# Projection bias as a matmul, eviction by ScalarE, and a new order of two queues in the first layer norm of a windowed-attention tower

### What is the reference?

```python
h = _L0_tok_ref(x, ...)                      # attention; ends in  out @ w2.T + b2
h = concatenate([cls_tok, h], axis=1)        # 4 x 3137 rows of 64
h = h + _L0_attn_ref(_layernorm(h), ...)     # linear attention, through gram matrices
h = h + _L0_ffn_ref(_layernorm(h), ...)      # 8 experts, the best 2 of each row
```

### What does the change do?

The bias row gets an fp16 copy `b2_h`, with the rest of the rounding in row 32, and `project` begins with one matmul that adds it for the whole block. `keep` moves the projected rows from PSUM straight to `res` and signals `h_ready`; statistics and normalise read them there, and `ln1` is gone. The order and lags of the queues change: ScalarE runs keep(s), high1(s - 3), turned1(s - 4); VectorE runs moments1(s - 2), stats1(s - 1), epsilon1(s - 2), normal1(s - 3); GpSimd's lags grow by one. The order of TensorE's queue stays.

```diff
@@ -77,6 +77,7 @@
         w1_l = sb("w1_l", [P, E * HID], F16)
         f2_h = sb("f2_h", [P, E * NM, C], F16)
         f2_l = sb("f2_l", [P, E * NM, C], F16)
+        b2_h = sb("b2_h", [P, C], F16)
         fb2_sb = sb("fb2_sb", [P, E * C], F16)
         one_rows = sb("one_rows", [P, P], F16)
 
@@ -454,11 +455,10 @@
 
             attn_steps([(take_tokens, 1), (low_part, 5), (normalise, 4), (shift, 3), (expert_low, 11)], None)
 
-            blocks_of(pool, [(lambda r, u, w, nt: ln_rstd(pool, r + 1, u, w, nt), 1),
-                             (lambda r, u, w, nt: ln_low(pool, r + 1, u, w, nt), 2)])
-
-
-            pool.wait_ge(S["kept"], G1 + 1)
+            blocks_of(pool, [(lambda r, u, w, nt: ln_rstd(pool, r + 1, u, w, nt), 2),
+                             (lambda r, u, w, nt: ln_low(pool, r + 1, u, w, nt), 3)])
+
+
             pool.wait_ge(S["mB"], MB)
 
             def constant(r, u, w, nt):
@@ -564,12 +564,13 @@
                 nc.scalar.activation(dst[:, :], src, ACT.Copy).then_inc(S["ends_copied"], 1)
 
             def keep(r, u, w, nt):
-                act.wait_ge(S["h_ready"], r + 1)
+                act.wait_ge(S["h_done"], r + 1)
                 if w == P:
-                    ins = nc.scalar.activation(res[:, bass.ds(r * NT, NT), :], h2[u][:, :, :], ACT.Copy)
+                    dst, n = res[:, bass.ds(r * NT, NT), :], P
                 else:
-                    ins = nc.scalar.activation(res_t[0:TAIL, :, :], h2[u][0:TAIL, :, :], ACT.Copy)
-                ins.then_inc(S["kept"], 1)
+                    dst, n = res_t[0:TAIL, :, :], TAIL
+                src = ps_h[u][0:n, 0:nt * C].rearrange("p (t c) -> p t c", c=C)
+                nc.scalar.activation(dst, src, ACT.Copy).then_inc(S["h_ready"], 1)
 
             def high1(r, u, w, nt):
                 if past(r, 2):
@@ -585,7 +586,7 @@
                     ins = nc.scalar.activation(x1t_t[:, 0:B * TW].rearrange("p (t n) -> p t n", n=TW),
                                                src.rearrange("p (t n) -> p t n", n=P)[:, :, 0:TW], ACT.Copy)
                 ins.then_inc(S["t_copied"], 1)
-            blocks_of(act, [(turned1, 3), (high1, 2), (keep, 0)])
+            blocks_of(act, [(keep, 0), (high1, 3), (turned1, 4)])
 
             def high(r, u, w, nt):
                 if past(r, 2):
@@ -642,6 +643,10 @@
             dve.wait_ge(S["zeroed"], 2)
             dve.wait_ge(S["vb_done"], 1)
             nc.vector.tensor_tensor(b2_bc[:, :], bank(7)[:, 0:C], b2_bc[:, :], ALU.add).then_inc(S["vb_ready"], 1)
+            dve.wait_ge(S["vb_ready"], 1)
+            nc.vector.tensor_copy(b2_h[:, :], b2_bc[:, :]).then_inc(S["vb_ready"], 1)
+            dve.wait_ge(S["vb_ready"], 2)
+            nc.vector.tensor_tensor(b2_h[32:33, :], b2_bc[32:33, :], b2_h[32:33, :], ALU.subtract).then_inc(S["vb_ready"], 1)
 
             def scores(g, u):
 
@@ -718,28 +723,18 @@
             attn_steps([(sums, 4), (scores, 3), (q_low, 2), (reciprocals, 4), (maxima, 3), (k_low, 2), (v_low, 5), (o_low, 7),
                         (turn, 4), (pairs, 5), (expert_low, 11)], None)
 
-            dve.wait_ge(S["vb_ready"], 1)
             dve.wait_ge(S["late"], 3 * 16)
 
-            def ln1(r, u, w, nt):
-                dve.wait_ge(S["h_done"], r + 1)
-                if past(r, 2):
-                    dve.wait_ge(S["kept"], r - 1)
-                    dve.wait_ge(S["lnorm"], r - 1)
-                n = min(w, P if w == P else TAIL)
-                src = ps_h[u][0:n, 0:nt * C].rearrange("p (t c) -> p t c", c=C)
-                rows = h2[u][0:w, 0:nt, :]
-                if w != P:
-                    nc.vector.tensor_copy(rows[n:w], res_t[n:w, :, :]).then_inc(S["cls_in"], 1)
-                    dve.wait_ge(S["cls_in"], 1)
-                nc.vector.tensor_tensor(rows[0:n], src, b2_bc[0:n, None, :].broadcast_to([n, nt, C]),
-                                        ALU.add).then_inc(S["h_ready"], 1)
+            def kept_rows(r, w):
+                return res[:, bass.ds(r * NT, NT), :] if w == P else res_t[0:w, :, :]
 
             def stats1(r, u, w, nt):
                 dve.wait_ge(S["h_ready"], r + 1)
-                ln_stats(dve, h2[u][0:w, 0:nt, :], u, w, nt)
+                ln_stats(dve, kept_rows(r, w), u, w, nt)
 
             def moments1(r, u, w, nt):
+                if past(r, 2):
+                    dve.wait_ge(S["lnorm"], r - 1)
                 ln_moments(dve, r + 1, u, w, nt)
 
             def epsilon1(r, u, w, nt):
@@ -748,8 +743,8 @@
             def normal1(r, u, w, nt):
                 if past(r, 2):
                     dve.wait_ge(S["llo"], r - 1)
-                ln_normalise(dve, h2[u][0:w, 0:nt, :], r + 1, u, w, nt)
-            blocks_of(dve, [(moments1, 1), (normal1, 2), (epsilon1, 1), (ln1, 0), (stats1, 0)])
+                ln_normalise(dve, kept_rows(r, w), r + 1, u, w, nt)
+            blocks_of(dve, [(moments1, 2), (stats1, 1), (epsilon1, 2), (normal1, 3)])
 
 
             dve.wait_ge(S["g_done"], G1 + 1)
@@ -928,6 +923,7 @@
             pe.wait_ge(S["o_free"], 2 * AB + 4)
             pe.wait_ge(S["o_hi"], 2 * AB)
             pe.wait_ge(S["late"], 3 * 16)
+            pe.wait_ge(S["vb_ready"], 3)
             for b in range(B):
                 nc.tensor.matmul(ps_g[b], x1t_t[:, B * TW:B * TW + P], wpk_h[:, 0:P + 1], start=True, stop=False,
                                  skip_group_check=True)
@@ -936,13 +932,15 @@
                 if past(r, 2):
                     pe.wait_ge(S["h_ready"], r - 1)
                 n = P if w == P else TAIL
+                nc.tensor.matmul(ps_h[u][0:n, 0:nt * C], one_rows[:, 0:n], b2_h[:, None, :].broadcast_to([P, nt, C]), start=True,
+                                 stop=False, skip_group_check=True)
                 for t in range(nt):
                     first = r * T + r // NB * TAIL + t * P if w == P else t * TOK + NB * T
                     cols = bass.ds(first, n)
                     dst = ps_h[u][0:n, t * C:(t + 1) * C]
-                    nc.tensor.matmul(dst, o_h[:, cols], w2_h, start=True, stop=False)
-                    nc.tensor.matmul(dst, o_h[:, cols], w2_l, start=False, stop=False)
-                    ins = nc.tensor.matmul(dst, o_l[:, cols], w2_h, start=False, stop=True)
+                    nc.tensor.matmul(dst, o_h[:, cols], w2_h, start=False, stop=False, skip_group_check=True)
+                    nc.tensor.matmul(dst, o_h[:, cols], w2_l, start=False, stop=False, skip_group_check=True)
+                    ins = nc.tensor.matmul(dst, o_l[:, cols], w2_h, start=False, stop=True, skip_group_check=True)
                 ins.then_inc(S["h_done"], 1)
 
             def turn_gram(r, u, w, nt, b):
```

More of the change, by code:

```diff
@@ L196, in swin_linattn_moe @@
                  "mA mB ends_done ends_copied gram_right mp_sum mp_hi y_done y_ready cadd xa_ready xb_ready gate_done gate_ready "
-                 "gdiff gmax gahead gshift gcount gsel gtotal grec comb_ready cls_in kept vb_done vb_ready gexp "
+                 "gdiff gmax gahead gshift gcount gsel gtotal grec comb_ready vb_done vb_ready gexp "
                  "z_done h_hi h_lo e_done ye_ready yc_ready acc_ready stored0 stored1 fw_load fw_hi fw_lo").split()
```

### What did one profiled run look like?

How to read it: one execution, slowest core, us unless ns; L and a number is a source line. 1 busy time by engine, 2 the same in 40 slices (tenths; PEclk the granted TensorE clock), 3 DMA queues, 4 the chain that set the end, 5 groups by cost and what they waited for, 6 DMA issues and landing times.

```text
span 719.8 us, 40430 instructions
## 1 busy us (share of the span) xinstructions
PE 630.3 (88%) x16428; PEld 483.3 (67%) x16428; DVE 599.5 (83%) x1787; ACT 504.3 (70%) x1132; POOL 513.5 (71%) x694
## 2 busy tenths in 40 slices
PE   3698999999999757756999999999999999999995
PEld 2587887888788756644666666666666666666665
DVE  3564677877978399955999999999999999999993
ACT  3665588878976244432788887888878888878884
POOL 5454467757664166632888888888888888888887
PEclk9999967757666555555999999999999999999998
DMA  6122212111200000000000000000000000000000
GB/s 177 30 68 68 68 38 69 40 45 39 63 20 15 4 1 1 0 1 1 10 10 10 8 7 13 9 7 7 7 7 15 7 7 7 7 15 7 9 10 13
DMA packets 22366, 16.97 MB, mean 24 GB/s; under 512 B 14377, under 2 KB 20010, under 8 KB 22314
## 3 DMA queue, kind: packets, MB, share of 16 engines
q1 hardware_dynamic: 22314, 16.27, 8.6%
HBM read 9.84 MB, written 3.21 MB: 18 GB/s over the span
## 4 chain that ended last, share of the span: by engine, by line
PE 34%; POOL 25%; issue 16%; DVE 14%; ACT 7%; POOLq 1%; DMA 1%; SPq 0%; ACTq 0%; DVEq 0%
POOL yc L487 12%; POOL acc L493 10%; PE ps L909 9%; PE ps L922 9%; DVE ln_n L325 4%; PE ps L893 4%; DVE hl L855 2%; POOL xt L335 2%; DVE smax L301 2%; PE ps L874 2%; ACT hh L613 2%; DVE h L735 1%; ACT ye L621 1%; ACT xa L602 1%; PE ps L876 1%
## 5 line engine op out<-in xcount | busy, mean ns | idle before, releaser
L855 DVE SCALAR_TENSOR_TENSOR hl<-ps,hh 128x512 f16<-128x512 f32 (+1 forms) x400 | 258.8, 666 | 6.1 <-ACT hh L613 2.7
L613 ACT ACTIVATE hh<-ps 128x512 f16<-128x512 f32 (+1 forms) x400 | 232.9, 587 | 37.7 <-PE ps L1046 37.2
L1061 PEld LDWEIGHTS ps<-f_h,hh 128*128 128x128 f16 x1600 | 147.4, 98 | 75.7 <-DVE hl L855 38.3
L1061 PE MATMUL ps<-f_h,hh 128*128 128x64 f16 x1600 | 181.9, 193 | 17.5 <-DVE hl L855 17.5
L1063 PE MATMUL ps<-f_h,hl 128*128 128x64 f16 x1600 | 182.0, 193 | 0.0
L1062 PE MATMUL ps<-f_l,hh 128*128 128x64 f16 x1600 | 182.0, 193 | 0.0
L1062 PEld LDWEIGHTS ps<-f_l,hh 128*128 128x128 f16 x1600 | 143.9, 98 | 19.9
L1045 PE MATMUL ps<-xa,w_h 128*128 128x512 f16 (+1 forms) x400 | 151.2, 378 | 0.0
L487 POOL TENSOR_TENSOR yc<-ye,comb 128x256 f32<-128x256 f32 (+1 forms) x200 | 130.5, 652 | 29.0 <-ACT ye L621 11.2
L1046 PE MATMUL ps<-xb,w_l 128*128 128x512 f16 (+1 forms) x400 | 150.9, 377 | 0.0
L1063 PEld LDWEIGHTS ps<-f_h,hl 128*128 128x128 f16 x1600 | 144.2, 98 | 0.0
(11 more groups left out here) (148 smaller groups left out, 1402.2 us busy)
## 6 DMA issues: line engine op xcount, KB each, us to landing
xf<-in_x SPq DMA_DIRECT2D x24, 224.0 KB, 3.7
xv<-xs SPq DMA_DIRECT2D x28, 112.0 KB, 2.0
out_dram<-acc SPq DMA_DIRECT2D x24, 128.0 KB, 2.0
stage<-in_f SPq DMA_DIRECT2D x12, 128.0 KB, 3.2
xf<-in_x SPq DMA_DIRECT2D x8, 112.0 KB, 2.7
stage<-in_fb SPq DMA_DIRECT2D x4, 128.0 KB, 3.3
late_consts<-in_late SPq DMA_DIRECT2D x1, 357.0 KB
score_tables<-in_tables SPq DMA_DIRECT2D x1, 344.0 KB, 5.4
```

The costliest lines, as they stand in the source:

```text
L613: nc.scalar.activation(hh[e % 2][:, m, 0:n], z_src(e, m, n), ACT.Relu).then_inc(S["h_hi"], 1)
L855: nc.vector.scalar_tensor_tensor(hl[e % 2][:, m, 0:n], z_src(e, m, n), 0.0, hh[e % 2][:, m, 0:n], ALU.max, ALU.subtract).then_inc(S["h_lo" ...
L1061: nc.tensor.matmul(dst, hi, f2_h[:, f * NM + m, :], start=False, stop=False, skip_group_check=True)
```

### How fast was the old version?

| what | before |
|---|---|
| median of 3 runs (lowest, highest) | 719.13 us (717.12, 720.18) |
| the profiled execution's own time, its span | 721.62 us, 719.8 us |
| VectorE, TensorE, ScalarE, GpSimd busy, share of the span | 83%, 88%, 70%, 71% |
| from 240 to 338 us: VectorE, TensorE, ScalarE, GpSimd busy | 71.52, 63.00, 35.11, 45.01 us |
| from 240 to 338 us: granted TensorE clock, share of full speed | 0.50 |

### Faster or slower?

Slower: a run takes 3.1% more time than it did.

The changed kernel takes 741.29 us (median of 4 runs, 740.64 to 741.97) against 719.08 us of the kernel before: a ratio of 1.0312, with a 95% interval of 1.0288 to 1.0336. It is slower by 22 us. The profiled execution took 741.18 us, with a span of 739.3 us.

What follows compares the result with a forecast made beforehand. A one-step loop through ScalarE's and TensorE's queues was taken to bound the 25-block stage: 3.8 to 3.9 us a block against 2.51, 21 x 1.3 = 27 us, less about 1.5 for filling; 719 + 26 = 745 us, range 736 to 752.

Steps and rivals of the forecast that it cites:

- ScalarE's new order closes a loop of one step.: 25-block stage: high part, low part, turn and gram, projection, keep, next high part run in series; before, two steps lay between.
- The loop costs 3.8 to 3.9 us a step.: 25-block stage: 0.49, 0.78, 1.83, up to 0.28, about 0.41 and 0.1 us make 3.8 to 3.9, against 2.51.
- 21 steps make 27 us, and filling the pipeline gives back 1.5.: 25-block stage: some 21 blocks each cost 1.3 us more, 27 us; filling the pipeline gets about 1.5 us cheaper.
- VectorE's queue sets the pace, and without its bias add a block would need about 2.1 us.: 25-block stage: VectorE's queue paces the 2.51 us a block; taking out its 0.42 us add alone gives about 2.1.
- The way to the other side, keep done before the high part is ready, about 709 us.: 25-block stage: the loop doesn't bind, VectorE paces at 2.1 us a block, about 709 us; chance of faster 0.06.

### Why was the prediction right on the loop, and where a term and a premise were off?

In what follows, keep is ScalarE's copy of a block's projected rows into `res`, the high part its fp16 rounding of the normalised block, the low part GpSimd's remainder of that rounding; the turn is TensorE's transposition of the block, ahead of its gram matmuls, and the turned copy ScalarE's copy of the result. Epsilon, power and normalise are the layer norm's steps on VectorE, GpSimd and VectorE.

The cause of the 22 us is a loop of one step through two queues in order. ScalarE's new queue runs keep of block s ahead of the high part of block s - 3. Keep waits for the projection of block s, and in TensorE's queue that stands behind the turn and gram of block s - 4, which need the high part of block s - 4. Each step therefore runs in series. The number that shows it: with four blocks projected ahead instead of three, and nothing else changed, the kernel took 708.2 us in place of 741.3; that is 1.5% less than before the change (ratio 0.9851, interval 0.9808 to 0.9895).

Step by step:

- *ScalarE's new order closes a loop of one step.* Right. In the changed kernel's trace keep waits 50.0 us in total for the projection, the turn 40.5 us for the low part, the low part 42.1 us for the high part. With keep moved last on ScalarE the stage got 11.0 us shorter; with the bias matmul left out, 2.8 us; so order, far more than work, is what costs. The moved work with the old orders and lags, but keep first on ScalarE, took 719.4 us, no different from before: the high part then lags by 2, and the projection depends on a high part of two steps back.
- *The loop costs 3.8 to 3.9 us a step.* Mis-sized. Two rounds running measured 3.70 and 3.58 us, and a block took 3.63 us in the mean. Turn to the projection's end was put at 1.83 + 0.28 = 2.11 us and measured 2.00 and 1.89 in the same rounds: the bias matmul, put at 0.28, was worth 0.11 us a block when it was left out; keep with its hand-over was put at 0.41 + 0.1 = 0.51 us and measured 0.42, since the next high part starts 0.28 us after keep, 0.10 ahead of keep's end. The other two terms held: 0.48 against 0.49 from high part to low part, and 0.79 against 0.78 from there to the turn.
- *21 steps make 27 us, and filling the pipeline gives back 1.5.* The 21 steps from the fourth keep to the last took 76.18 us against 52.68, 23.5 more. The filling gave back 4.2 us where 1.5 was put (first to fourth keep 2.56 us, before 6.76), and the end, which the sum left out, took 1.3 (last keep to last turned copy 7.74 against 6.48). That makes 20.6 us for the stage, where 26 was forecast; the medians differ by 22.2 and the two profiled executions by 19.6. The forecast of 745 us was 3.7 us over the measured 741.3, inside its range of 736 to 752.
- *VectorE's queue sets the pace, and without its bias add a block would need about 2.1 us.* Its second half failed. The first half fits the trace: before the change VectorE waits only 4.4 us in the stage, at the first block and the last. But with the add gone and the loop of the change not closed, in the run that took 719.4 us, a block still took 2.56 us and VectorE waited 6.8 us for the power. Right beneath VectorE's queue lies a circle of one step in the old order, and it held that run: epsilon, 0.24 us to the power, 1.24 to normalise, 1.03 to the next epsilon, 2.51 us. The 2.1 us came with the new orders and the longer lead of the projection together: 2.12 us a block, with VectorE's queue all but without gaps. There epsilon stands ahead of normalise, so the circle spans two steps, and normalise waited for the power only twice, 0.6 us in all. The longer lead with the old orders was not run.
- *The way to the other side, keep done before the high part is ready, about 709 us.* It didn't come about in the changed kernel. The kernel with four blocks projected ahead, where the loop doesn't bind, took 708.2 us with 2.12 us a block, so the price was right.

The Trainium skill's page "Perfetto Trace Analysis", section "Identifying the Most-Contended Engine", says to find the engine with the highest occupancy and to optimise that one first. In this stage that engine is VectorE, busy for 59.48 of 66.00 us before the change, and 0.42 us a block were taken from it: by itself that changed nothing (ratio 1.0009, interval 0.9974 to 1.0044). The same page of the Trainium skill, section "Optimization Strategy", says to follow each gap on the engine to the semaphore and the instruction behind it. The traces bear that out: three rows of waits in the changed kernel are the loop.

What stays open: turned copy, high part, low part and turn are a circle of 2.51 us as well, and no run shows what it alone would hold the kernel to, though neither trace shows the low part waiting for the high part. A run made to tell the limits of the kernel before apart, with the high part ahead of the turned copy and epsilon ahead of normalise, took 728.5 us, because VectorE's own queue then needed 2.81 us a block.

### What carries over to other kernels?

When a stage's lag is raised in a software pipeline, walk round every circle that it is part of and count the steps: the sum of the durations divided by the steps that the circle spans is a floor for the pace, whatever the engines' busy shares say. A consumer's lag and its producer's lead belong together: here, with keep first in its queue, the high part's lag of 3 called for a projection 4 ahead, and that one number was worth 33 us. Taking work off the busiest engine pays only as far as the next circle: here that lay at the same 2.5 us a block, and 0.42 us less work brought nothing.

### What did the runs show of the hardware?

- An epsilon of 0.17 us placed right behind the moments that it reads, and normalise placed right ahead of the bias add, cost VectorE 0.3 us a block (2.81 us against 2.51) with the same instructions. Before, normalise began 0.08 us ahead of the moments' end and epsilon 0.09 us ahead of normalise's end; in the other order epsilon began 0.04 us behind the moments' end and the add, which waits for that normalise, 0.13 us behind normalise's.
- ScalarE's copy of a block into `res` took 0.384 us from PSUM, in the changed kernel, and 0.406 us from SBUF, before. The Trainium skill's page "VectorE: DVE Perf Modes", section "Specifications", says that ScalarE sits closer to PSUM; the trace agrees.
- The granted TensorE clock of the stage was 0.50 before the change, 0.52 after it, and 0.84 with four blocks projected ahead, where TensorE was busy for 38.06 of 56.00 us in place of 46.02 of 86.50; before the change it was busy for 42.43 of 66.00 us. About 0.5 is the lower of its two levels (1.2 of 2.4 GHz), and 0.84 is a mean that lies nearer the upper one.
